# Where VectorE does its norms and combines, and in which order ScalarE copies transposes, in a row of attention steps

**Trace summary.** How to read it: one execution, slowest core, us unless ns; L and a number is a source line. 1 busy time by engine, 2 the same in 40 slices (tenths; PEclk the granted TensorE clock), 3 DMA queues, 4 the chain that set the end, 5 groups by cost and what they waited for, 6 DMA issues and landing times.

```text
span 1799.3 us, 26916 instructions
## 1 busy us (share of the span) xinstructions
PE 1546.2 (86%) x9156; PEld 962.8 (54%) x9157; DVE 929.6 (52%) x2545; ACT 848.7 (47%) x2043; POOL 416.8 (23%) x287
## 2 busy tenths in 40 slices
PE   3799999872499999398988697899999999999997
PEld 3456565552255555145555464556565656565664
DVE  2367777852011111255545566757575757566641
ACT  1477767640122222145555454564655555555542
POOL 4201230214200000430000133523333333342300
PEclk9899999985699999699999898999999999999998
DMA  5300000027111112224000000000000000000000
GB/s 97 118 1 1 1 2 1 1 74 259 65 35 47 35 47 82 62 62 154 13 13 1 12 29 20 6 4 4 4 4 4 15 4 4 15 16 16 27 9 21
DMA packets 43354, 62.32 MB, mean 35 GB/s; under 512 B 5406, under 2 KB 34532, under 8 KB 43236
## 3 DMA queue, kind: packets, MB, share of 16 engines
q1 hardware_dynamic: 37956, 45.05, 7.5%
q0 software_dynamic: 5280, 15.73, 3.2%
HBM read 39.81 MB, written 18.87 MB: 33 GB/s over the span
## 4 chain that ended last, share of the span: by engine, by line
PE 38%; DVE 9%; ACT 5%; issue 5%; POOL 2%; DMA 0%; ACTq 0%; DVEq 0%; POOLq 0%
PE pair L1933 9%; PE pair L1901 6%; PE pair L1848 5%; PE pair L1817 4%; PE pair L1828 3%; PE pair L1916 3%; PE pair L1868 3%; PE pair L1941 3%; ACT local_prob L1621 2%; DVE local_prob L1455 2%; DVE xn L1513 2%; PE pair L1910 1%; DVE local_prob L1434 1%; ACT local_probT L1630 1%; DVE sb_w L1472 1%
## 5 line engine op out<-in xcount | busy, mean ns | idle before, releaser
L482 DVE TENSOR_TENSOR_SCAN sb_prod<-big,scan_floor 128x128 f32<-128x128 f32 (+3 forms) x256 | 202.4, 855 | 82.2 <-PE pair L620 58.2
L1621 ACT ACTIVATE local_prob<-local_prob,local_neg_max 128x256 f32<-128x256 f32 (+3 forms) x384 | 190.2, 498 | 48.4 <-DVE local_neg_max L1434 48.0
L1630 ACT ACTIVATE local_probT<-pair 128x512 f32<-128x512 f32 x192 | 111.5, 590 | 212.7 <-PE pair L1828 212.1
L1347 POOL TENSOR_TENSOR local_rnorm<-local_norm_sq,half 128x16 f32<-128x16 f32 x32 | 93.0, 2905 | 460.5 <-DVE local_norm_sq L1486 460.5
L1933 PE MATMUL pair<-local_probT,big 128*128 128x512 f32 (+1 forms) x352 | 160.4, 606 | 2.9 <-ACT local_probT L1708 2.9
L1025 PE MATMUL pair<-big,moe_x_inT 128*128 x320 | 152.6, 605 | 7.3 <-ACT moe_x_inT L965 7.3
L935 DVE TENSOR_TENSOR moe_hidden<-pair,moe_act_gate 128x512 f32<-128x512 f32 x40 | 27.7, 692 | 199.9 <-PE pair L1025 199.9
L1828 PE MATMUL pair<-ident,local_prob 128*128 128x128 f32 x768 | 119.2, 282 | 12.2 <-DVE local_prob L1450 4.5
L1828 PEld LDWEIGHTS pair<-ident,local_prob 128*128 128x128 f32 x768 | 86.2, 141 | 79.2 <-issue 58.9
L1848 PE MATMUL pair<-local_probT,big 128*64 128x128 f32 x1440 | 103.8, 284 | 27.4 <-ACT local_probT L1630 27.4
L1848 PEld LDWEIGHTS pair<-local_probT,big 128*64 128x64 f32 x1440 | 79.1, 139 | 82.0 <-issue 45.8
(11 more groups left out here) (228 smaller groups left out, 2757.8 us busy)
## 6 DMA issues: line engine op xcount, KB each, us to landing
big<-w SPq DMA_DIRECT2D x8, 1024.0 KB, 14.1
moe_in<-sb_zero SPq DMA_DIRECT2D x1, 5120.0 KB, 16.5
moe_x_in<-moe_in SPq DMA_DIRECT2D x10, 512.0 KB, 3.8
moe_out<-moe_y_out POOLq DMA_DIRECT2D x10, 512.0 KB, 3.3
big<-w SPq DMA_DIRECT2D x8, 512.0 KB, 12.3
big<-wqkv SPq DMA_DIRECT2D x2, 1536.0 KB, 6.2
big<-w SPq DMA_DIRECT2D x4, 640.0 KB
moe_in<-h SPq DMA_DIRECT2D x4, 512.0 KB, 2.9
```

Source lines behind the costliest of these rows:

```text
L482: dve.tensor_tensor_scan(prod[s % 2][:, qd, 0:w][:, ::-1], keep[s % 2][:, qd, 0:w][:, ::-1], scan_floor[:, N - w:N][:, ::-1], 0.0, ALU.mul ...
L1621: last = act.activation(own, own, ACT.Exp, bias=neg_max[:, a % 2, hd:hd + 1], scale=-1.0, accum_out=sums[:, a % 2, hd:hd + 1])
L1630: act.activation(probT[:, k, :], RING[SLOT["t", no] % 3], ACT.Copy).then_inc(turned_sb, 1)
```

**Timings so far.**

| | before |
|---|---|
| time, median of 3 | 1801.87 us |
| profiled execution, time | 1800.87 us |
| profiled execution, span | 1799.3 us |
| PE busy | 1546.2 us (86%) |
| DVE busy | 929.6 us (52%) |
| ACT busy | 848.7 us (47%) |
| POOL busy | 416.8 us (23%) |
| mean granted TensorE clock | 0.949 |

**Task.**

```python
h = L0_tok(x, ...)                            # embedding
h = h + L0_attn(_layernorm(h), ...)           # stick-breaking attention
h = h + L0_ffn(_layernorm(h), ...)            # mixture of experts
h = h + L1_attn(_layernorm(h), ...)           # causal attention, 8 heads of 64
h = h + L1_ffn(_layernorm(h), ...)            # enters two layers: windowed attention + gated FFN
```

```python
t = tokens * rsqrt(mean(tokens * tokens) + eps) * rms_w
attn = softmax(where(causal_mask, -max, q @ k.T * scale))
out = (attn @ v) * gates
pred_values = einsum('bhne,hed->bnd', out, wo)
```

**Change tried.** Each of `combine` and the two norms is cut in two parts, which may stand in different steps, and all of them get other steps. `combine(b, k)` adds one expert's output; moments and application of a norm are one step apart, and GpSimd's power stands in the step of the moments. With `FIRST = -40`, `START = 8`: combines move from steps -37, -31, -30 to -38, -36, and -32 with -31; the causal norms from -35, -28, -20 to -37, -30, -23 (applied one later); the entering norms from -21, -13, -5, 3 to -22, -14, -6, 2 (applied one later). The rotary tables are made at step -8, not -7. The power of sequence 1 moves between two gathers of GpSimd. On ScalarE, in a step whose predecessor was wide, the copies of its 3 or 4 transposes come ahead of the exponentials: in even steps all of them ahead of both groups, in odd steps the first two ahead of the first group and the rest ahead of the second.

```diff
-    COMBINE_AT = [FIRST + 3, FIRST + 9, FIRST + 10]
-    NORM_AT = [FIRST + 5, FIRST + 12, FIRST + 20]
-    ENTER_AT = [FIRST + 8 * b + 19 for b in range(B)]
-    LATE_AT, TABLES_AT, CLEAR_AT = -START, -START + 1, 3
+    COMBINE_AT = [(FIRST + 2, FIRST + 2), (FIRST + 4, FIRST + 4), (FIRST + START, FIRST + START + 1)]
+    NORM_AT = [FIRST + 3, FIRST + START + 2, FIRST + 2 * START + 1]
+    ENTER_AT = [FIRST + START * b + 18 for b in range(B)]
+    LATE_AT, TABLES_AT, CLEAR_AT = -START, -START, 3
...
-                        if b >= 1 and t == 1:
-                            ca_norm.on_pool(pool, half, [b - 1] if b == 1 else [])
+                        if b in (1, 2) and t == 1:
+                            ca_norm.on_pool(pool, half, [b - 1])
...
-                    if g in NORM_AT:
+                    if g in NORM_AT[1:]:
                         ca_norm.on_pool(pool, half, [NORM_AT.index(g) + 1])
...
+                def causal_moments(b):
                     dve.wait_ge(combined, 2 * T * (b + 1))
                     ca_norm.take_moments(dve, b, h)
+
+                def causal_norm(b):
                     if b >= 1:
                         dve.wait_ge(cx_ps, 2 * b)
                     ca_norm.apply(dve, b, h, xn, 0)
...
+                def enter_moments(b):
+                    dve.wait_ge(h_mid, T * (b + 1))
+                    norm.take_moments(dve, b, h)
+
                 def enter(b):
                     dve.wait_ge(kept_out[b], 16)
-                    norm.on_dve(dve, b, h, h)
+                    norm.apply(dve, b, h, h, b * T)
...
-                    if g in COMBINE_AT:
-                        combine(COMBINE_AT.index(g) + 1)
+                    for b, at in enumerate(COMBINE_AT):
+                        for k in range(2):
+                            if g == at[k]:
+                                combine(b + 1, k)
                     if g in NORM_AT:
-                        causal_norm(NORM_AT.index(g) + 1)
+                        causal_moments(NORM_AT.index(g) + 1)
+                    if g - 1 in NORM_AT:
+                        causal_norm(NORM_AT.index(g - 1) + 1)
                     if g in ENTER_AT:
-                        enter(ENTER_AT.index(g))
+                        enter_moments(ENTER_AT.index(g))
+                    if g - 1 in ENTER_AT:
+                        enter(ENTER_AT.index(g - 1))
...
                     if last_turns >= 1:
                         copy_t(a - 1, 0)
-                    if 0 <= a < STEPS:
-                        exp(a, 0)
-                    for name, n in part(g, 0):
-                        piece(name, n)
-                    if 0 <= a < STEPS:
+                    if last_turns >= 3:
+                        for name, n in part(g, 0):
+                            piece(name, n)
+                        copy_t(a - 1, 1)
+                        if a % 2:
+                            exp(a, 0)
+                        for name, n in part(g, 1):
+                            piece(name, n)
+                        for k in range(2, last_turns):
+                            copy_t(a - 1, k)
+                        if a % 2 == 0:
+                            exp(a, 0)
                         exp(a, 1)
-                    if last_turns >= 2:
-                        copy_t(a - 1, 1)
-                    for name, n in part(g, 1):
-                        piece(name, n)
-                    if last_turns >= 3:
-                        copy_t(a - 1, 2)
-                    if last_turns >= 4:
-                        copy_t(a - 1, 3)
+                    else:
...
```

More of the change, by code:

```diff
@@ L1395, in _, with combine @@
             def _(dve):
-                def combine(b):
+                def combine(b, k):
                     dve.wait_ge(gathered[b], 16 * 2 * T)
[L1399 to L1406, removed]
+                    if k == 1:
+                        dve.wait_ge(combined, (2 * b + 1) * T)
+                    for t in range(b * T, (b + 1) * T):
+                        dve.scalar_tensor_tensor(h[:, t, :], y_in[:, k, t, :], share[:, k, t:t + 1], h[:, t, :],
+                                                 ALU.mult, ALU.add).then_inc(combined, 1)
+                def causal_moments(b):
                     dve.wait_ge(combined, 2 * T * (b + 1))
                     ca_norm.take_moments(dve, b, h)
+                def causal_norm(b):
                     if b >= 1:
@@ L1573, in _ @@
                 dve.wait_ge(made, 3)
-                combine(0)
+                for k in range(2):
+                    combine(0, k)
+                causal_moments(0)
                 causal_norm(0)
@@ L1739, in _ @@
                         copy_t(a - 1, 0)
-                    if 0 <= a < STEPS:
-                        exp(a, 0)
-                    for name, n in part(g, 0):
-                        piece(name, n)
-                    if 0 <= a < STEPS:
-                        exp(a, 1)
-                    if last_turns >= 2:
-                        copy_t(a - 1, 1)
-                    for name, n in part(g, 1):
-                        piece(name, n)
-                    if last_turns >= 3:
-                        copy_t(a - 1, 2)
-                    if last_turns >= 4:
-                        copy_t(a - 1, 3)
+                    if last_turns >= 3:
[10 more added lines that the diff above has]
+                            exp(a, 0)
+                        exp(a, 1)
+                    else:
+                        if 0 <= a < STEPS:
+                            exp(a, 0)
+                        for name, n in part(g, 0):
+                            piece(name, n)
+                        if 0 <= a < STEPS:
+                            exp(a, 1)
+                        if last_turns >= 2:
+                            copy_t(a - 1, 1)
+                        for name, n in part(g, 1):
+                            piece(name, n)
                     for name, n in part(g, 2):
```

**Forecast.** TensorE sets the end of a ring of waiting engines, its idle time the price; 16.5 + 3.5 + 6 + 1 + 4 = 31 us off 1801.9, taken as 28, gives 1774 us, range 1760 to 1788.

**After the run.** The kernel now needs 2.2% less time.

The changed kernel took 1761.39 us (median of 4 runs, 1759.7 to 1762.98) against 1801.93 us for the kernel before: 40.5 us less, a ratio of 0.9775 with a 95% interval of 0.9758 to 0.9792.

What follows compares the result with a forecast made beforehand.

Steps and rivals of the forecast that it cites:

- The long gaps: Entering norms of sequences 2 and 3: power asked one step earlier takes 8.5 us and 8 us off TensorE's idle time.
- The clock's term: Products behind both long gaps, where TensorE came out at a lower clock: about 1.75 us each, 3.5 us together.
- The named cause: Entering norms of sequences 2 and 3: VectorE idled 6.41 us for GpSimd's power, queued behind the rotary embedding's three operations.
- The price: What stays at the long gaps: 1.4 us applying the norm, some 2 us for moments one step earlier, partly hidden.
- The short norms: Entering norms of sequences 0 and 1 and two causal norms, split: about 1.5 us each, 6 us together.
- Combines and tables: Combines and rotary tables moved to other steps: about 1 us.
- The copies: Wide steps, transposed copies ahead of exponentials: 4 us kept, since exponentials, division and next transposes come up to 1.5 us later.
- the ceiling of 15 us: Most the copies can win: value products waited 27.4 us for transposed copies, 12.5 us of it the first long gap.
- the forecast's fear: Behind wide steps: exponentials come up to 1.5 us later, and the division and next transposes with them.
- The discount: Whole kernel: some of the 31 us summed comes back as other waits, so 28 us is taken.
- The strongest way to be slower: 16 steps behind wide ones: late exponentials delay next transposes 2 us each, 32 us, ending about 1807 us; slower 0.03.

**Why the prediction was right in direction and range, and too small.**

The main cause of the 40.5 us is that TensorE no longer waits in this row of steps for two things: for maxima that came late because a norm stood whole on VectorE and waited for GpSimd (with the norms and combines moved alone the kernel took 1772.75 us, 30 us less than 1803.07 us), and for copies of transposes that stood behind exponentials (with the copies moved alone 1787.09 us, 16 us less). The norms are the larger part. The forecast was 1774 us, 28 us less, range 1760 to 1788; the time, 1761.39 us, is just inside, and that owes more to the width of the range than to the sum.

By the lengths of the steps the kernel after took 17.9 us off at the two long gaps, 7.6 us at the short norms, 2.2 us behind the last combine and 15.1 us in nine steps behind wide ones; all other steps together gave 1.6 us, a dip of the clock at the start of attention took 1.7 us, and attention began 2.1 us later for reasons ahead of it. That is 40.6 us. The forecast's terms for the first four were 20, 6, 1 and 4 us.

**The long gaps: right, and near in size.** TensorE idled 12.49 and 9.94 us while the norms of sequences 2 and 3 waited; the forecast took 16.5 us off for the gaps and 3.5 us for the lower clock behind them, 20 us. The steps around them shrank by 12.0 and 8.3 us with the norms alone, 9.6 and 8.3 us in the kernel after. The clock's term was a little large: TensorE's busy time in these six steps fell from 46.2 to 43.6 us, 2.6 us. Behind the first gap, where 1.75 us were counted, nothing came back in the kernel after: the gap is 3.74 us long there, and the sixteen products behind it took 1.98 us, before 1.97 us. The named cause, GpSimd's power behind the rotary embedding, is shown by itself: with the power moved ahead and all else as before, VectorE's wait fell from 6.41 to 1.12 us, TensorE's gap from 12.49 to 7.20 us, and the kernel took 10.7 us less. The other half went with the norms split and started a step earlier, which no run takes apart. The price was named ("moments one step earlier, partly hidden") and is seen once in full: the step that holds the moments of sequence 3 grew by 3.0 us.
The Trainium skill, page "PSUM — Partial Sum Buffer", section "Engine vs sequencer instructions", says that the queues of ScalarE, VectorE and GpSimd are strict FIFO; this case's trace agrees: GpSimd had been asked for four numbers per partition, a job of 1.0 us, and took them up only behind three operations of 2.90, 2.34 and 1.90 us.

**The short norms: right, a little small.** 6 us were forecast for two entering norms and two causal norms. The steps behind the entering norms lost 2.2 us each, the steps behind the causal norms 1.9 us each, one step grew by 0.6 us: 7.6 us. Of these, the 3.9 us behind the causal norms come with the copies alone too.

**Combines and tables: right, small.** 1 us forecast, 2.2 us in the step behind the last combine. The tables' new place did not pay in the kernel after: two steps on, a step takes 5.25 us (4.72 us before, 4.31 us with the norms and combines moved alone).

**The copies: the step that failed, by size.** The forecast gave the copies "at most about 15 us" and kept 4 us, since "the exponentials then come up to 1.5 us later, and the division and the next transposes with them". Measured: 16.0 us with the copies alone; in the traces the nine steps behind wide ones in the first three sequences that hold no norm's wait lost 1.5 to 1.9 us each, 15.1 us together. Two errors are in it. First, the lateness was charged as if it lay on the path. Before, in a step of 512 keys, the division ended at 907.51 us, and the next transposes, held up by TensorE's own products and the next logits, started at 910.67 us: 3.2 us were to spare. Of these the change used up 1.9 us by making the step shorter and 1.0 us by making the division later, and 0.33 us are left; the first transposes need only the first half of the division, which is over 1.7 us ahead. With the exponentials delayed further in odd steps, by 2.6 us in the one looked at, the kernel took 1787.18 us, the same as the 1787.09 us without that delay. Second, the ceiling of 15 us was read from one row of the waits, that of the value products, which the copies alone reduced only from 27.4 to 21.1 us. Late copies were waited for elsewhere too: they kept banks of the ring, for which the transposes idled 1.47 us in one step, and projections idled 0.96 and 0.53 us. Where the forecast's fear was right is a step in which VectorE makes the rotary tables (2.4 us) behind the late division: there the lateness went on to TensorE, 0.9 us.

**The discount: near in size, by luck.** "Some of it will come back as other waits" took 3 us off. Other steps got no longer on the whole, they gave 1.6 us; from g = 12 on all steps have the same lengths within 0.02 us in both traces. What did come back, 3.8 us, was a dip of the clock and the later start of attention, which the forecast did not name.

**The strongest way to be slower** charged 2 us of lateness in 16 steps. It did not happen. What decides is the time to spare between the division and the next transposes, and what else VectorE has to do behind the division; both could have been read from the timeline of the kernel before.

**What to carry to other kernels.**

When an engine's queue is reordered, what the later operation loses is paid only beyond its time to spare: read in the timeline when its last consumer ends and when the engine that sets the end would have come to need it, and charge the difference, not the delay. Take off from the time to spare the waits that the same change removes, since the bottleneck then comes earlier (here 1.9 of 3.2 us). A tiny operation on an engine used by others as a helper costs the queue ahead of it; ask for it a step early, in a step where that queue is empty. Two fixes for waits in the same step do not add up (here 3.9 us were counted twice), so measure each alone.

**What the runs showed of the hardware.**

VectorE's multiplication of probabilities by the inverse sums (128x512) takes 0.69 us by itself and 1.5 to 2.2 us whenever a GpSimd operation runs at the same time. Of 48 such operations between 1045 and 1400 us before, 32 beside no GpSimd work took 0.69 us each, and 16 beside it 1.53 to 2.20 us. Before, beside GpSimd and, in the second fence, alone:

```profile
1085.51 2.36 POOL L1349 TENSOR_TENSOR sb_w<-sb_w 128x1024 f32<-128x1024 f32 x1
...
1086.62 1.80 DVE L1455 TENSOR_TENSOR local_prob<-local_prob,local_inv 128x512 f32<-128x512 f32 x1
...
1088.02 2.16 POOL L1353 TENSOR_TENSOR sb_w<-sb_w,local_rnorm 128x1024 f32<-128x1024 f32 x1
...
1088.53 2.20 DVE L1455 TENSOR_TENSOR local_prob<-local_prob,local_inv 128x512 f32<-128x512 f32 x1
```

```profile
1112.68 0.69 DVE L1455 TENSOR_TENSOR local_prob<-local_prob,local_inv 128x512 f32<-128x512 f32 x1
```

GpSimd's addition ends at 1087.87, VectorE's operation at 1088.42; GpSimd's next ends at 1090.18, VectorE's at 1090.73: 0.55 us behind it both times, whenever it had started. The same 0.55 us stand behind the end of GpSimd's operation in all 16. So VectorE's operation did not get done before GpSimd was.
The Trainium skill, page "SBUF — State Buffer", section "SBUF: two separate sides", says that VectorE and GpSimd take the pair of ports that they share as an exclusive lock for a whole instruction, the one that comes second being blocked, where VectorE's operation has two SBUF inputs and GpSimd's reads SBUF; the trace agrees.
This does not explain the change's gain, since GpSimd's work was as long after as before (417.4 and 416.8 us), but it is a price of GpSimd work in these steps that its own busy time does not show: up to 1.5 us for one operation of VectorE.

The second finding is how little noise a step has: from g = 12 on, where the kernels do the same, lengths of the same step in six traces agree within 0.02 us, while the start of the attention moved by up to 4.0 us from run to run for reasons ahead of it. Differences of a few us between whole kernels are best read from the steps.
